# One ordered list of steps over token quarters, with attention beside q/k/v units and beside fc2

### What does this kernel compute?

```
ada = silu(c) @ ada_w + ada_b                  # 6 vectors of 576 for a sequence
shift_msa, scale_msa, gate_msa, shift_mlp, scale_mlp, gate_mlp = split(ada, 6)
x = x + gate_msa * attention(modulate(layernorm(x), shift_msa, scale_msa))
x = x + gate_mlp * mlp(modulate(layernorm(x), shift_mlp, scale_mlp))

def attention(x):                               # 16 heads of 36, D = 576
    qkv = (x @ qkv_w + qkv_b).reshape(n, t, 3, H, DH)
    attn = softmax(einsum('nthd,ntkd->nthk', q * DH ** -0.5, k))   # within a token, over its heads
    out = einsum('nthk,ntkd->nthd', attn, v).transpose(0, 2, 1, 3).reshape(n, t, d)
    return out @ proj_w + proj_b

def mlp(x):                                     # 576 -> 2304 -> 576, exact gelu
    return gelu(x @ fc1_w + fc1_b) @ fc2_w + fc2_b
```

### Which lines change?

The work is one list for all of the kernel. Its main units are, for each quarter, 9 tiles of q and k features (`U`) and 4 token-major half tiles of values (`V`), and then for each quarter 9 pairs of fc1 tiles (`M`) and 12 parts of fc2 (`D`). Attention rounds are laid beside the units: one beside every second q/k/v unit from the 17th on (16 rounds), and one beside every fc2 unit of quarters 0 and 1 (8 rounds each). Projection and the transposes go between units as they come due. The q and k features are stored across heads (feature first, head second), and loaded by long runs; in the loaded k the 8 tokens of a group lie side by side. V is stored token-major and loaded straight into the layout that the product with V reads, in 8 loads a tile; its transposes on TensorE are gone. Fc2's weights take the place of the q/k/v weights once these are done.

```diff
...
-NORM_AT = 2
-TURNS_AT = 4
+ROUNDS_FROM = 17
+SPARE_BANKS = (7, 3, 4)
+ROOMS = ("S0 S1 A0 A1 A2 A3 A4 S0 S1 A0 " "G0 G1 G2 " "S0 S1 S0 S1 S0 S1 S0 S1 S0 S1 " "S0 S1 R0 R1 R2 S0 S1 S0 S1").split()
+EVACUATED = {"U": "u", "V": "v", "P": "p", "M": "m", "D": "d"}
 
...
+    main = []
+    for c in range(NQ):
+        main += [("U", c, f) for f in range(QK_TILES)]
+        main += [("V", TQ * c + u, h) for u in range(TQ) for h in range(2)]
+    first_m, first_d = {}, {}
+    for c in range(NQ):
+        first_m[c] = len(main)
+        main += [("M", c, m) for m in range(PAIRS)]
+        first_d[c] = len(main)
+        main += [("D", (c * TQ + u) * 2 + h, p) for u in range(TQ) for h in range(2) for p in range(PARTS)]
+    starts = [ROUNDS_FROM + 2 * i for i in range(4 * GT)]
+    starts += [first_d[0] + i for i in range(2 * GT)] + [first_d[1] + i for i in range(2 * GT)]
+    s_at, t_at, o_at = {}, {}, {}
+    for g, n in enumerate(starts):
+        s_at[n], t_at[n + 2], o_at[n + (3 if g < 4 * GT else 2)] = g, g, g
...
+    for n, unit in enumerate(main):
+        if unit[0] == "U" and unit[2] == 0:
+            need("L", unit[1], 2, n)
+        if unit[0] == "M" and unit[2] == 0:
+            need("N", unit[1], 2, n)
+        if n in s_at:
+            put(("S", s_at[n], 0))
+        if n in t_at:
+            put(("T", t_at[n], 0))
+        fill(*unit)
+        if n in s_at:
+            put(("max", s_at[n], 0))
+        if n in t_at:
+            put(("te", t_at[n], 0))
+        for j in loads.get(n, ()):
+            put(("l", j, 0))
+        if n in s_at:
+            g = s_at[n]
+            put(("E", g, 0))
+            if g == 6 * GT - 1:
+                moves += [(n, ("q", 3, k)) for k in range(6)]
+        if n in o_at:
+            g = o_at[n]
+            put(("O", g, 0), ("oe", g, 0))
+            if g % GT == GT - 1:
+                t = g // GT
+                if t + 2 < NT:
+                    moves += [(max(n, 13 * (t // TQ + 1) + 15), ("k", t + 2, e)) for e in range(8)]
+                turns += [("X", t, 0), ("X", t, 1), ("P", t, 0), ("P", t, 1)]
+                if t % TQ:
+                    turns += [("w", t // TQ, 0)] + [("N", t // TQ, k) for k in range(3)]
...
-        qkv_dram = nc.dram_tensor("qkv_by_features", (NQ, 2, 3 * D, QT), F16).ap()
+        qk_dram = nc.dram_tensor("qk_by_features", (NQ, 2, 2 * D, QT), F16).ap()
+        v_dram = nc.dram_tensor("v_by_heads", (NQ, QT, HEADS, 2 * DH), F16).ap()
         @block.sync
...
+                if step == "u":
+                    u = a * QK_TILES + b
+                    sp.wait_ge(u_low, u + 1)
+                    sp.dma_start(qk_dram[a, :, b * P:(b + 1) * P, :].rearrange("s f t -> f s t"), qk_out[:, u % 3, :, :]).then_inc(qk_stored[u % 3], 16)
+                if step == "v" and b == 1:
+                    c, at = a // TQ, a % TQ * P
+                    sp.wait_ge(v_low, 2 * a + 2)
+                    sp.dma_start(v_dram[c, at:at + P], v_out[:, a % 2, :, :]).then_inc(v_stored[a % 2], 16)
+                if step == "q":
+                    if b == 0:
+                        for u in range((a + 1) * QK_TILES - 3, (a + 1) * QK_TILES):
+                            sp.wait_ge(qk_stored[u % 3], 16 * (u // 3 + 1))
+                        if a == 0:
+                            sp.wait_ge(wq_low, 3 * KC)
+                            sp.wait_ge(consts_set, CONSTANTS - 1)
+                            load_masks(0)
+                        elif a == 1:
+                            weights_done(sp, WP_FIRST, W1_FIRST)
+                            load_masks(1)
+                        else:
+                            sp.wait_ge(s_mm, GT * TQ * (1 if a == 2 else 3))
+                    k, part = b // 3, (1, 0, 0, 0, 0, 1)[b]
+                    rows = slice(b % 3 * DH, (b % 3 + 1) * DH)
+                    sp.dma_start(qk_in[a % 2 if a < 2 else 0][rows, k], qk_dram[a, part, k * D:(k + 1) * D, :].rearrange("(d h) t -> d h t", h=HEADS)
+                                 ).then_inc(qk_loaded[a], 16)
+                if step == "k":
+                    c, i = a // TQ, a % TQ
+                    if b == 0:
+                        sp.wait_ge(v_stored[0], 16 * (c + 1))
+                        sp.wait_ge(v_stored[1], 16 * (c + 1))
+                        if a >= 2:
+                            sp.wait_ge(o_mm, GT * (a - 1))
+                        else:
+                            sp.wait_ge(consts_set, CONSTANTS - 1)
+                    sp.dma_start(v_blk[b:P:E, i, :, 0:2 * DH],
+                                 v_dram[c, b * R + i * TB:b * R + (i + 1) * TB].rearrange("t h c -> h t c")).then_inc(v_loaded[a], 16)
         @block.tensor
...
+                if step == "V":
+                    s, u, at = a // TQ % 2, a % TQ, 2 * D + b * HALF
+                    if a == 0 and b == 0:
+                        pe.wait_ge(wq_low, 3 * KC)
+                    bank_free(step, a, b)
+                    for i, (xa, wa) in enumerate(passes(ln_h[:, s], ln_l[:, s], ln_b[:, s, :], wq_h, wq_l)):
+                        last = pe.matmul(ps[:, fill_bank(step, a, b), 0:HALF], xa[:, u * P:(u + 1) * P], wa[:, at:at + HALF],
+                                         start=(i == 0), stop=(i == PASSES - 1))
+                    last.then_inc(v_mm, 1)
                 if step == "S":
-                    c, tile, j0 = a // GQ, a // 4, a % 4 * 4
-                    s = c % 2
-                    if a % 4 == 0:
-                        pe.wait_ge(v_loaded[tile % 2], 32 * (tile // 2 + 1))
-                    if a % GQ == 0:
-                        pe.wait_ge(qk_loaded[s], 32 + 96 * (c // 2 + 1))
-                    if a == 0:
-                        pe.wait_ge(u_low, BEFORE - BEFORE % 3)
-                        pe.wait_ge(gates_set, 2)
-                        pe.wait_ge(mods_set, 4)
-                        pe.wait_ge(ln1_low, len(early_turns))
+                    c = a // (GT * TQ)
+                    room = qk_in[c if c < 2 else 0]
+                    if a % (GT * TQ) == 0:
+                        pe.wait_ge(qk_loaded[c], 96)
+                        if c < 2:
+                            pe.wait_ge(mask_in[c], 32)
+                    if before_round[a]:
+                        pe.wait_ge(turn_low, before_round[a])
                     if a >= 2:
                         pe.wait_ge(exp_done, a - 1)
+                    queries = room[0:QKM, 0].rearrange("p h (e r) -> p (h e) r", e=E)
+                    keys = room[0:QKM, 1].rearrange("p h (r e) -> p h r e", e=E)
                     for k in range(4):
-                        at = tile % TQ * TB + j0 + k
-                        last = pe.matmul(ps[:, BANK_S + a % 2, k * P:(k + 1) * P], qk_block[0:QKM, s, 0, :, at],
-                                         qk_block[0:QKM, s, 1, :, at], start=True, stop=True)
+                        j = a % (GT * TQ) * 4 + k
+                        last = pe.matmul(ps[:, BANK_S + a % 2, k * P:(k + 1) * P], queries[:, :, j], keys[:, :, j, :], start=True, stop=True)
                     last.then_inc(s_mm, 1)
-                    if a:
-                        pe.wait_ge(v_copied, a)
-                    for k in range(4):
-                        last = pe.transpose(ps_half[:, BANK_V, k * 2 * DH:(k + 1) * 2 * DH], v_block[0:2 * DH, tile % 2, :, j0 + k],
-                                            ident_h[0:2 * DH, 0:2 * DH])
-                    last.then_inc(v_mm, 1)
...
+                if step == "M":
+                    s = a % 2
                     if b == 0:
...
+                        pe.wait_ge(turn_low, turn_at["N", a, 2] + 1)
+                    if a == 0 and b in (0, 4):
+                        weights_done(pe, W1_FIRST, W1_FIRST + KC * (1 + b // 4))
+                        pe.wait_ge(fc1_bias_in, 32)
+                    bank_free(step, a, b)
+                    for u in range(2):
+                        m = 2 * b + u
+                        for i, (xa, wa) in enumerate(passes(ln_h[:, s], ln_l[:, s], ln_b[:, s, :], w1_h, w1_l)):
+                            last = pe.matmul(ps[:, fill_bank(step, a, b), u * QT:(u + 1) * QT], wa[:, m * P:(m + 1) * P], xa,
                                              start=(i == 0), stop=(i == PASSES - 1))
+                    last.then_inc(fc1_mm, 1)
+                if step == "D":
+                    c, u, half = a // 4, a // 2 % 2, a % 2
+                    bank, cols = fill_bank(step, a, b), slice(half * HALF, (half + 1) * HALF)
+                    if b == 0:
+                        bank_free(step, a, b)
+                    each = MF // PARTS
+                    for m in range(each * b, each * (b + 1)):
+                        if u == 0 and half == 0 and m % 2 == 0:
+                            pe.wait_ge(g_low, c * PAIRS + m // 2 + 1)
+                            if c == 0:
+                                weights_done(pe, W2_FIRST + m // 2, W2_FIRST + m // 2 + 1)
```

(127 more changed lines are left out.)

1264 lines of the change are left out of this document (565 added, 699 removed).

### What does the profiler show before the change?

How to read it: one execution, slowest core, us unless ns; L and a number is a source line. 1 busy time by engine, 2 the same in 40 slices (tenths; PEclk the granted TensorE clock), 3 DMA queues, 4 the chain that set the end, 5 groups by cost and what they waited for, 6 DMA issues and landing times.

```text
span 531.6 us, 11306 instructions; the slowest of 8 cores (516.6 to 531.6 us)
## 1 busy us (share of the span) xinstructions
PE 456.5 (86%) x3883; PEld 371.6 (70%) x3883; DVE 264.0 (50%) x596; ACT 183.9 (35%) x454; POOL 100.3 (19%) x87
## 2 busy tenths in 40 slices
PE   3656869799749958991989999999999999999996
PEld 0145658587548846881767778888888888888885
DVE  0573696654646825573776775535432543242223
ACT  1153442274536635661663243211311121111110
POOL 4400251203899500003630000000000000000000
PEclk9958897789779988997878999999999999999999
DMA  7999756716994579149330020001000100010001
GB/s 163 258 231 267 219 172 152 167 30 166 213 226 129 150 175 218 49 79 157 112 114 1 2 91 1 2 1 46 1 2 1 46 1 2 1 46 1 1 2 46
DMA packets 50366, 49.71 MB, mean 94 GB/s; under 512 B 13242, under 2 KB 41411, under 8 KB 50182
## 3 DMA queue, kind: packets, MB, share of 16 engines
q1 hardware_dynamic: 48886, 43.65, 33.4%
q0 software_dynamic: 1424, 5.33, 3.8%
HBM read 39.26 MB, written 9.44 MB: 92 GB/s over the span
## 4 chain that ended last, share of the span: by engine, by line
PE 59%; DMA 16%; SPq 11%; DVE 6%; issue 5%; ACT 2%; DVEq 0%; ACTq 0%
PE ps L1222 20%; PE ps L1250 19%; DMA qkv_by_features<-qkv_out 9%; PE ps L1112 6%; DMA big<-qkv_by_features 5%; SPq L481 5%; PE ps L1194 4%; PE ps L1144 3%; DMA big<-L_cond_qkv_w 2%; PE ps L1036 2%; SPq L497 2%; PE ps L1160 2%; SPq L489 2%; SPq L381 1%; DVE qkv_out L881 1%
## 5 line engine op out<-in xcount | busy, mean ns | idle before, releaser
L1250 PE MATMUL ps<-big 128*128 128x288 f16 x864 | 117.0, 286 | 0.0
L1250 PEld LDWEIGHTS ps<-big 128*128 128x128 f16 x864 | 84.4, 98 | 19.5
L771 ACT ACTIVATE big<-ps,f_bias 128x256 f32<-128x256 f32 x72 | 34.0, 474 | 169.8 <-PE ps L1222 163.5
L1112 PE MATMUL ps<-xh,big 128*128 128x256 f16 (+1 forms) x504 | 74.4, 300 | 16.3 <-DVE qkv_out L881 11.2
L984 DVE CAST big<-big 128x256 f16<-128x256 f32 x72 | 21.1, 293 | 114.2 <-ACT big L771 114.1
L1112 PEld LDWEIGHTS ps<-xh,big 128*128 128x128 f16 (+1 forms) x504 | 52.8, 107 | 27.7 <-issue 18.5
L1144 PE MATMUL ps<-big 116*128 116x128 f16 x128 | 34.9, 407 | 23.5 <-DMA big<-qkv_by_features 19.7
L1222 PE MATMUL ps<-xh,w_l 128*128 128x256 f16 x360 | 51.1, 273 | 0.0
L1222 PE MATMUL ps<-xh,w_h 128*128 128x256 f16 x360 | 51.1, 273 | 0.0
L881 DVE SCALAR_TENSOR_TENSOR qkv_out<-ps,qkv_out 128x256 f16<-128x256 f32 (+2 forms) x76 | 24.4, 346 | 46.2 <-ACT qkv_out L721 46.2
L1222 PE MATMUL ps<-xl,w_h 128*128 128x256 f16 x288 | 43.2, 273 | 0.0
(11 more groups left out here) (151 smaller groups left out, 672.6 us busy)
## 6 DMA issues: line engine op xcount, KB each, us to landing
big<-qkv_by_features SPq DMA_DIRECT2D x24, 288.0 KB
qkv_by_features<-qkv_out SPq DMA_DIRECT2D x52, 128.0 KB, 4.3
tok<-L_cond_fc_w POOLq DMA_DIRECT2D x9, 576.0 KB, 6.8
w_l<-L_cond_ada_w SPq DMA_DIRECT2D x8, 576.0 KB, 9.6
stage_gates<-L_cond_fc_w SPq DMA_DIRECT2D x6, 576.0 KB, 5.9
big<-qkv_by_features SPq DMA_DIRECT2D x16, 144.0 KB
big<-L_cond_qkv_w SPq DMA_DIRECT2D x4, 448.0 KB, 11.5
tok<-x SPq DMA_DIRECT2D x8, 216.0 KB, 14.4
```

The source lines that it names most:

```text
L771: act.activation(gelu[:, m % 3, :], ps[:, fc1_bank(m), 0:QT], ACT.Gelu, bias=f_bias[:, m:m + 1], scale=1 / WSCALE).then_inc(gelu_done, 1)
L1112: last = pe.matmul(ps[0:m, bank, 0:QT], wa[:, b * P:b * P + m], xa[:, quarter(a)], start=(i == 0), stop=(i == PASSES - 1))
L1250: last = pe.matmul(ps[:, 2 * u + k, 0:HALF], ga[:, m % 3, u * P:(u + 1) * P], wa[:, m, k * HALF:(k + 1) * HALF], start=(m == 0 and i == 0) ...
```

### What were the times without the change?

| | |
|---|---|
| time, median of 3 (lowest to highest) | 534.15 us (533.98 to 535.64) |
| span of the profiled execution, slowest core | 531.6 us |
| spans of the 8 cores | 516.6 to 531.6 us |
| TensorE (PE) busy | 456.5 us, 86% |
| VectorE (DVE) busy | 264.0 us, 50% |
| ScalarE (ACT) busy | 183.9 us, 35% |
| GpSimd (POOL) busy | 100.3 us, 19% |
| moved by DMA | 49.71 MB in 50366 packets |

### What happened to the run time?

Run time went up by 5.1%.

The changed kernel took 1.051 times the time of the kernel before (95% interval 1.046 to 1.057): 560.9 and 561.1 us against 534.07 us (533.9 to 535.6). The median of all its four executions is 578.66 us, because in two of them (596.2 and 596.8 us) the cores of one die ran at a lower clock, 0.79 to 0.83; the ratio leaves those out. The profiled execution has a span of 559.3 us, 531.6 us before.

A forecast was written before the change was run, and what follows sets the result against it. The prediction took TensorE to bound the kernel. Its terms summed as 534 - 28 - 17 - 10 - 3 - 8 + 6 = 474 us, with a range of 450 to 504 us.

The forecast's parts named there:

- The start, bound by weight transfers, stays.: Opening of the kernel, before the first full-speed work: taken as bound by weight transfers and unchanged, with no term in the sum.
- Two thirds of the 42 us of idle time go, -28 us.: TensorE between 60 and 260 us, idle 42 us: dense fills beside every attention round remove about two thirds, -28 us.
- The scores matmul: 128 score matmuls, 273 ns each: keys read in runs of eight, about 140 ns expected, the strided weight load's price, -17 us.
- V's transposes, -10 us: Transposes of V on TensorE, 12.6 us, disappear; -10 us of that was counted.
- The half-empty tile, -3 us: The half-empty fourteenth tile is no longer made, -3 us.
- The clock, -8 us: TensorE's granted clock, 0.84 to 0.91 between 60 and 260 us: denser work should raise it somewhat, -8 us.
- Bank waits and the queue, +6 us: Bank waits in the tighter list and 64 short-run V loads on the one store/load queue cost +6 us.
- The named way to the slower side: SyncE falls behind on V loads, rounds wait, attention beside fc2 lowers the clock to 0.87: about 545 us; slower given 0.07.

### Why was the prediction wrong?

The main cause of the outcome is the opening. The changed kernel began its second quarter 40.4 us later than the kernel before (112.6 us against 72.2), won 11.0 us back behind it, and ended 29.4 us later. Two chains made the opening long, side by side: the work ahead of the first tiles (q/k weights written across heads, and modulation vectors by one-column matmuls), and the first store of q/k features, which stood behind prefetches in SyncE's queue and held ScalarE: there are three store buffers, so its fourth copy waits for the first store, and the next conversion of weights waits behind that copy. With both shortened, and the features' reordering left out, the ratio fell from 1.051 to 1.006. With the first shortened alone it was 1.034, with the second alone 1.039: neither alone gives half of what the two give together (0.017 and 0.012 of 0.045). Within the first chain the scattered writes are shown by themselves; that the modulation vectors cost anything in the end is not shown, since with these alone made as before the ratio was 1.044, an interval (1.037 to 1.050) that overlaps that of the changed kernel (1.046 to 1.057).

The opening turned the sign, but it is only about half of the error. The forecast, 474 us, wanted everything behind the opening to become 60 us shorter; from the second quarter on it became 11.0 us shorter. Without the opening's loss the kernel would have come to about 523 us (an estimate, 534 less 11), still far above the range of 450 to 504 us.

- "The start, bound by weight transfers, stays." This is the step that failed first, and it turned the sign. In the kernel before the last weights for the first tile landed at about 30 us, and the conversions behind them took 0.95 us each. In the changed one, ten conversions took 2.6 us each on ScalarE and again on VectorE, and TensorE's modulation work ended at 41 us in place of 29. The first tile started 23.7 us later, the fifth 36 us later. The rearrangement is visible in the diff as a write 16 elements apart. The kernel before with nothing but such writes took 1.032 times its time, 17 us. The Trainium skill, "SBUF — State Buffer", section "Door 1: The DMA port swizzle (why `[64,N]` ≈ `[32,N]`)", says that SBUF is reached in lines of 16 bytes and that two-byte data may be stepped by up to 8 elements for free; the step here is 16. The trace agrees as far as it goes, with no run at a smaller step: 0.68 us for 576 columns side by side, 2.6 us scattered.
- "Two thirds of the 42 us of idle time go, -28 us." This step failed as well, and it is the largest miss behind the opening. From the first scores to the end TensorE was idle 33.2 us before and 47.8 us after (medians of the 8 cores; 39.6 and 48.5 us on the slowest). The waits for loaded q and k inside that stretch did go (19.7 us before, and only one load wait after, 14.3 us, in front of the very first scores), but new waits came: 13.6 us of the product with V for the low half of the probabilities (12 times, about 1 us each), 8.7 us of transposes for normalized tokens, 5.0 us of a q/k tile for its normalized features, 4.3 us of the projection. A dense unit beside each round was enough for the transfers, but the next step of a chain of three engines stands only one or two units behind the last in the list. This split is read from the traces; no run moved the steps further apart. The two thirds had no row behind them.
- The scores matmul, "about 140 ns, -17 us": measured 112 ns, 14.4 us for 128 where it had been 34.9, so -20.5 us. That reading in runs is cheaper was right; the remaining price was not the strided weight load, which kept its 150 ns while the matmul fell to 112. Queries are still loaded with their old step, so the cost had been in the moving operand, the keys, now in runs of 8 elements, 16 bytes.
- V's transposes, -10 us: gone, with 12.6 us of busy time. The half-empty tile, -3 us: the products that make q, k and v are busy 105.6 us in place of 107.4. These savings are in TensorE's busy time (456.5 to 438.8 us, although the first modulation vectors cost 12 us more), and behind the first scores: 385.8 us busy before, 368.2 us after (medians of the cores). Of these 17.6 us the added idle time took 14.6 back.
- The clock, -8 us: not given. From the first scores to the end it was 0.94 before and 0.95 after, and in the longer opening, where TensorE was idle about half of the time, it was 0.68 to 0.71 from 40 to 160 us; the kernel before had 0.69 between 27 and 60 us and 0.91 from 60 to 100. After the stop in front of the fifth tile the next two tiles took 2.9 and 2.8 us for their 14 matmuls, at a granted clock of 0.50 and 0.51 (the 1.2 GHz level), where the ones behind them took 1.5 us at 1.00. Idle time and clock also traded places between runs: with the weights converted in their own order and the modulation made as rows, TensorE was idle 34.0 us behind the first scores, but at a clock of 0.92, and that stretch took as long (415.4 us). So the two terms, -28 and -8, are better judged as one, and together they gave nothing.
- Bank waits and the queue, +6 us: the queue was priced for the wrong place. No wait of TensorE in the trace was ended by a load of V. Waits for a bank to be copied out behind the first scores came to 5.3 us. The one SyncE queue did harm at the start, where seven weight loads, biases and two x tiles stand ahead of the first store: with the weights converted in their own order and the modulation made as rows, ScalarE waited 20.9 us for that store, and 6.4 us once five of the weight loads, the biases and the x tiles were moved behind stores.
- The named way to the slower side, a queue that falls behind, was near the cause, but for the loads of V and not for the first stores; it was given 7%, and the attention beside fc2 that should have pulled the clock down left it at 0.96 to 1.00. That its 545 us lies near the measured 561 is luck.

What stays open: with both chains shortened the second quarter still starts 20.8 us later than before (93.0 against 72.2) and the first scores wait 14.6 us for the load of q and k. The order of the list (next weights' conversions on ScalarE between copies of finished tiles, first scores eight units behind the last q/k tile of their quarter) may be the reason; it was not run.

### What carries over to other kernels?

Price the opening of a rewrite first, step by step to the first full-rate matmul: a gain in a steady stretch is easily smaller than one chain of conversions at the front. Where a layout change has to be paid somewhere, look at how far apart every write places neighbouring elements, and at how early that write stands. Before prefetches go on the queue that also carries the first stores, count the store buffers: when they are full, an engine's in-order list stops, and with it work behind the copy that has nothing to do with the store. And undo suspects together as well as one by one, since two chains of the same length hide each other.

### What did the runs show of the hardware?

- Conversion from float32 to float16 with elements written 32 bytes apart: 2.6 us for 576 columns against 0.68 us on ScalarE, 2.6 against 0.75 us on VectorE; for 896 columns 4.2 against 0.95 us and 4.0 against 1.17 us.
- A matmul whose 128 moving columns lie 64 bytes apart took 273 ns, with runs of 16 bytes 112 ns, with the stationary operand read the same way in both. Four of the first kind took 1.07 to 1.12 us at either level of the clock, four of the second 0.40 to 0.46 us at the full level and 0.62 to 0.63 us at half of it.
- Float32 matmuls of one column with 128x128 weights took about 0.23 us each (2.29 us for ten), with the weight loads busy for 22.1 of the 22.8 us; 100 of them and 20 with 64 columns of weights cost more than the 30 matmuls of up to 512 columns that hold the vector and stream the same weights (25.3 against 12.9 us).
- A store of 128 KB issued behind prefetches took 11.4 us to land, 3.0 us in the median of the same run. The same store, issued at nearly the same time (65.5 and 64.5 us), took 11.3 us directly behind other transfers of its queue and 2.4 us when nothing had been issued there for 20 us. Issuing was slowed too: two x tiles 7.48 us in the busy stretch, 1.15 us in a quiet one.
